# Gate projections moved one round later each, in a fused attention and quantized feed-forward layer

### Which function is being tuned?

```python
h = layernorm(x) * (1 + ca) + sa                      # ca, sa, ga, cb, sb, gb: rows made from c
q, k, v = split(h @ w_qkv.T)                          # 16 heads of 8
q, k = rope_xpos(q, k)
scores = einsum('bhtd,bhsd->bhts', q, k) * 8 ** -0.5 * decay_mask
y = einsum('bhts,bhsd->bhtd', scores, v)
yn = groupnorm(y) * gn_weight + gn_bias               # mean, variance of a head over all tokens
x = x + ga * ((silu(h @ w_gated.T) * yn) @ w_proj.T)
h = layernorm(x) * (1 + cb) + sb
x_scale = maximum(max(abs(h), axis=-1), 1e-6) / 127
x_q = clip(round(h / x_scale), -128, 127)
x = x + gb * ((x_q @ weight_q.T) * x_scale * weight_scale + bias)
```

### Which lines change?

- The gate projection of group 0 leaves the stretch before round 1. Those of groups 0, 1 and 2 are now in rounds 1, 2 and 3, where those of 1, 2 and 3 were. That of group 3 goes to round 6, behind the scores of its second tile. ScalarE's `gate_in` and GpSimd's `gate_y` follow; `gate_y` of group 3 stands behind the splitting of the weights.
- In round 5, VectorE's `mask_scores` of the second tile moves ahead of the rotation (`rope`) of group 7's first tile.
- At the end, VectorE's `finish` of group 3 moves behind `inverse` of group 5 (first tile) and between `scale` and `inverse` of group 7 (second tile); `finish` of group 4 and `unbias_second` move ahead of the two `add_bias`.
- Two `keep_warm` matmuls behind `feed_forward(GROUPS - 3)` go.

```diff
@@ gpsimd, loop over the groups
-                if 1 <= g <= EARLY:
-                    gate_y(g - 1)
+                if 2 <= g <= EARLY:
+                    gate_y(g - 2)
...
             for k in range(3):
                 split_weights(k)
+            gate_y(EARLY - 1)
@@ scalar, loop over the groups
                 if 1 <= g < EARLY:
-                    gate_in(g)
+                    gate_in(g - 1)
+                if g == GROUPS - 1:
+                    gate_in(EARLY - 1)
...
-                if g == 0:
-                    gate_in(0)
@@ vector, round 5
                     prefix_v(g + 2, 0)
                     prefix_v(g + 2, 1)
+                    mask_scores(n + 1)
                     rope(g + 2, 0)
-                    mask_scores(n + 1)
                     rope(g + 2, 1)
@@ vector, the end
             absmax(last - 2)
-            finish(last - 4, 0)
             scale(last - 2)
             inverse(last - 2)
+            finish(last - 4, 0)
             modulate(last)
-            finish(last - 4, 1)
             absmax(last - 1)
             scale(last - 1)
             inverse(last - 1)
             absmax(last)
             scale(last)
+            finish(last - 4, 1)
             inverse(last)
+            finish(last - 3, 0)
+            finish(last - 3, 1)
+            unbias_second()
             add_bias(last - 1)
             add_bias(last)
-            unbias_second()
-            finish(last - 3, 0)
-            finish(last - 3, 1)
@@ tensor
                 if g >= 4:
-                    pe.wait_ge(g_ready, min(g - 3, EARLY))
+                    pe.wait_ge(g_ready, min(g - 3, EARLY - 1))
...
             def project_gate(g):
-                pe.wait_ge(ht_ready, min(g + 2, GROUPS - 1))
+                pe.wait_ge(ht_ready, g + 3 if g < EARLY - 1 else GROUPS - 1)
...
             project_qkv(2, 1)
-            project_gate(0)
             times_v(0, 1)
...
                     if g < EARLY:
-                        project_gate(g)
+                        project_gate(g - 1)
...
                     if g < EARLY:
-                        pe.wait_ge(g_ready, g + 1)
+                        pe.wait_ge(g_ready, g)
                     transpose_x(g + 3)
...
                     scores(g, 1)
+                    if g == GROUPS - 2:
+                        project_gate(EARLY - 1)
                     values_here(g)
...
                 if g == 3:
                     pe.wait_ge(ht_ready, GROUPS - 1)
+                    pe.wait_ge(g_ready, EARLY)
...
             feed_forward(GROUPS - 3)
-            keep_warm(2)
```

### What does the profiler show before the change?

How to read it: one execution, slowest core, us unless ns; L and a number is a source line. 1 busy time by engine, 2 the same in 40 slices (tenths; PEclk the granted TensorE clock), 3 DMA queues, 4 the chain that set the end, 5 groups by cost and what they waited for, 6 DMA issues and landing times.

```text
span 93.3 us, 4079 instructions
## 1 busy us (share of the span) xinstructions
PE 83.5 (89%) x1616; PEld 68.9 (74%) x1616; DVE 76.0 (81%) x254; ACT 55.3 (59%) x146; POOL 55.3 (59%) x93
## 2 busy tenths in 40 slices
PE   5977999999999999999899889989999999678760
PEld 5956759768779779777878668878799988457640
DVE  5688899879997997988989938588566979999980
ACT  0531891795881972972943914902427899998820
POOL 7663594197639639639841240594275899986600
PEclk9999999999999999999999999999999999999998
DMA  1999900127155136174056183720000000220233
GB/s 34 229 326 349 224 7 7 56 17 53 52 34 38 58 22 56 41 43 61 26 28 71 26 93 25 47 16 7 0 7 0 0 0 12 71 72 21 63 112 112
DMA packets 35952, 5.87 MB, mean 63 GB/s; under 512 B 29661, under 2 KB 35421, under 8 KB 35933
## 3 DMA queue, kind: packets, MB, share of 16 engines
q1 hardware_dynamic: 34708, 4.46, 30.5%
q10 hardware_dynamic: 1224, 1.15, 4.3%
HBM read 3.64 MB, written 1.97 MB: 60 GB/s over the span
## 4 chain that ended last, share of the span: by engine, by line
PE 46%; DMA 22%; SPq 7%; DVE 7%; ACT 5%; POOL 5%; issue 4%; DVEq 0%; ACTq 0%
PE pA L1092 9%; DMA VX<-values 8%; DMA values<-VB 7%; DMA CWmod<-wmod 7%; PE pQ L1033 6%; SPq L298 5%; PE pY L1105 4%; PE pY L1118 3%; POOL H L435 2%; PE pR L1072 2%; PE pQ L1046 2%; POOL rs L348 2%; DVE OUT L910 2%; PE pH L1021 1%; ACT Z L592 1%
## 5 line engine op out<-in xcount | busy, mean ns | idle before, releaser
L356 POOL TENSOR_TENSOR QK<-T 128x256 f32<-128x256 f32 x15 | 10.8, 728 | 14.4 <-DVE T L677 14.3
L1092 PE MATMUL pA<-QG,KX 128*128 128x128 f32 x128 | 17.8, 283 | 0.0
L528 ACT COPY QG<-pK 32x256 f32<-32x256 f32 x28 | 10.1, 362 | 10.8 <-PE pK L1058 10.3
L1092 PEld LDWEIGHTS pA<-QG,KX 128*128 128x128 f32 x128 | 15.5, 192 | 0.4
L514 ACT ACTIVATE KX<-pK,K 128x256 f32<-128x256 f32 x32 | 12.5, 477 | 0.5 <-PE pK L1141 0.4
L720 DVE TENSOR_TENSOR AM<-pA,K 128x512 f32<-128x512 f32 x16 | 10.9, 689 | 1.9 <-PE pA L1092 1.5
L1033 PE MATMUL pQ<-Wqkvg,HT 128*128 128x384 f32 x28 | 10.9, 490 | 0.0
L337 POOL TENSOR_SCALAR XN<-X,mv,rs 128x128 f32<-128x128 f32 x12 | 9.8, 826 | 0.6
L689 DVE TENSOR_TENSOR VB<-pQ,K 128x512 f32<-128x512 f32 x14 | 9.4, 682 | 0.0
L1105 PEld LDWEIGHTS pY<-AM,VX 128*32 128x32 f32 x480 | 5.3, 111 | 5.5 <-issue 4.0
L1000 PE MATMUL pA<-warm 128*128 128x128 f32 x46 | 8.1, 323 | 1.0 <-DVE warm L748 1.0
(11 more groups left out here) (178 smaller groups left out, 198.8 us busy)
## 6 DMA issues: line engine op xcount, KB each, us to landing
VX<-values SPq DMA_DIRECT2D x28, 32.0 KB, 3.0
out<-OUT SPq DMA_DIRECT2D x7, 128.0 KB, 1.8
values<-VB ACTq DMA_DIRECT2D x6, 128.0 KB
K<-consts SPq DMA_DIRECT2D x2, 256.0 KB, 5.7
X<-x SPq DMA_DIRECT2D x1, 512.0 KB, 7.7
X<-x SPq DMA_DIRECT2D x2, 128.0 KB, 3.0
Wqkvg<-wqkvg SPq DMA_DIRECT2D x1, 256.0 KB, 5.5
CWmod<-wmod SPq DMA_DIRECT2D x1, 256.0 KB, 6.1
```

The source lines that it names most:

```text
L356: pool.tensor_tensor(QK[:, g % 2, i, :], T1[:, n % 2, :], T2[:, n % 2, :], ALU.add).then_inc(qk_ready, 1)
L528: act.copy(QG[rows, b, q, :], pK[rows, 0:GW]).then_inc(qg_ready, 1)
L1092: ins = pe.matmul(pA[n % 2][:, P * m:P * m + P], KX[:, b, NJ * i + m, :, :].rearrange("p j s -> p (j s)"), QG[:, b, :, t], start=True, sto ...
```

### What were the times without the change?

| | us |
|---|---|
| median of 3 runs | 95.22 (95.06 to 95.37) |
| the profiled execution's own time | 95.14 |
| its span in the trace | 93.3 |
| PE busy | 83.5 (89%) |
| DVE busy | 76.0 (81%) |
| ACT busy | 55.3 (59%) |
| POOL busy | 55.3 (59%) |
| granted clock of TensorE, mean | 0.997 of full speed |

### What happened to the run time?

The kernel now needs 1.9% more time.

| | before | after |
|---|---|---|
| median, us | 95.3 (95.06 to 97.14, 4 runs) | 98.75 (96.53 to 100.98, 4 runs) |
| span of the profiled execution | 93.3 | 98.3 |
| DVE busy, us | 76.0 | 76.4 |
| PE busy, us | 83.5 | 85.1 |

The ratio of after to before is 1.0193, 95% interval 1.0131 to 1.0256: slower by 1.3 to 2.6%. The profiled execution of the kernel after took 100.22 us and is not in the ratio, which rests on 96.53 and 97.29 us; its trace carries only what other traces show too, unless said.

A forecast was written before the change was run, and what follows sets the result against it. TensorE's list bounds the rounds, group 7's values' trip from round 5, small steps of VectorE, ScalarE and TensorE the end. 0.43 + 0.2 = 0.63 us off 95.22 gives 94.6 us, range 94.1 to 95.2.

The forecast's parts named there:

- 0.43 us from a gate projection: Before round 1, at 19.79 us: group 0's gate projection stands on the chain; moving it takes 0.43 us off.
- 0.2 us from the end: At the end: about 0.25 us off ScalarE's start at 86.64 us, plus dummy matmuls gone; only 0.2 us kept of both.
- every later step shifts by up to 0.43 us: Rounds 1 to 3 keep one projection each, so all later steps, group 7's store too, come up to 0.43 us earlier.
- The rival that was too mild: Tail reordering delays VectorE's last steps about 0.5 us, values' trips swallow the 0.43 us: 95.7 us; chance of slower 0.10.
- A price of nothing: Round 6: group 3's gate projection falls into TensorE's wait for values under way from 52.46 to 62.9 us; no price.
- The mask, priced at nothing: Round 5: the mask placed earlier shortens that round but not the trip of group 7's values; counted as nothing.
- Group 7's values, on whose trip the forecast rested: From round 5 on their trip sets the end: stored at 52.46 us, loads landed at 62.9 us; earlier if TensorE is.

The follow-up runs named there:

- its second trace: The changed kernel run once more with no edit: 98.8 us median (97.06 to 101.52, 4 runs), ratio 1.0239; traced execution 98.29 us.
- the kernel with the shifted blocks: The kernel before with 18 tiny matmuls (72 instructions) put into an idle stretch of TensorE at 6.6 us: 97.84 to 101.94 us (4 runs), no ratio.

### Why was the prediction wrong?

It forecast 94.6 us by 0.43 us from a gate projection taken off TensorE's chain and 0.2 us from the end. The kernel became 1.9% slower (1.3 to 2.6%).

**The main cause.** Taking the projection of group 0 (0.43 us) off TensorE before round 1 is what made the kernel slower; in each of the four traces without this time a load of values then came 1.3 to 2.0 us late. With the gates alone moved the kernel is 1.3% slower (0.6 to 2.0%) and stops 1.31 us at 24.83 us for group 1's fourth load. With the whole change and a dummy matmul of 0.43 us in the old place the kernel is 1.0% over the one before (0.5 to 1.4%) instead of 1.9 or 2.4%, its executions in the ratio took 94.97 to 95.86 us instead of 96.53 to 98.29, and its trace has no late load. With a dummy of the same number of instructions but next to no time they took 96.13 to 96.88 us, and the trace has the stop. These runs show that TensorE's 0.43 us are at the root. That the time went into the late load rests on one trace of each kernel, two of the change. Those with the stop near 24.7 us are of executions of 100.22, 97.67 and 97.19 us, longer than those in the ratios; the trace with the load 2.0 us late, of 98.29 us, is in them.

**The step that failed: "every later step shifts by up to 0.43 us".** It failed twice. First, the chain of waits names one wait at each step, not the next one behind it. TensorE's next matmuls needed `XN` of group 3, a normalized x that GpSimd makes, which was ready at 20.70 us when TensorE came at 20.92 us: with the gate gone it was ready at 20.81 us, and TensorE started them at 20.91 us. Second, the values of a group go out to memory and come back, and TensorE can only gain what they allow: the loads of group 1's (issued by SyncE from 18.9 to 21.6 us) go back to a store of 15.4 us, ahead of the removed projection, so they could not come earlier with TensorE. They came later: with the gates alone moved the fourth issue took 1.53 us instead of 0.67, and the packets, done by 23.7 us before, ran on to 25.6 us (25.4 to 25.6 in the three traces), beside ScalarE's store for the next group. The forecast took the rounds up to round 5 for TensorE's list alone; the chain of the kernel before leaves TensorE between them too, for the store and the loads of group 4 (start us, us):

```profile
35.26 3.28 DMA values<-VB
...
40.60 3.89 DMA VX<-values
```

**The rival that was too mild.** For the slower end the prediction let the trips of the values swallow the 0.43 us and the new order of the end cost about 0.5 us, and put it at 95.7 us. It had no term for a load that gets longer. In three traces with the gate's time gone group 1's load cost 1.3 to 1.4 us; in a fourth group 2's cost 2.0 us. Where it falls differs from execution to execution; that one falls is what the four have in common.

**A price of nothing, in part wrong.** The gate projection of group 3, moved into round 6, was to fall into TensorE's wait for group 7's values. In both traces of the change and in that of the gates alone it stands on the chain of waits with its 0.43 us (at 63.09, 60.80 and 60.14 us), as TensorE came late into this round; in those with either dummy it does not. What it costs in time no run separates.

**How the load gets longer: shown in part.** In all eight traces together 224 load issues were read: 71 had a fetch of TensorE's code running in their first 0.67 us, and 25 of these took over 1.1 us; of the other 153, 7 did. So a fetch goes along with a long issue, and does not force one. In the three traces with the stop near 24.7 us the fetch began between 20.98 and 21.23 us, within 0.06 us of the fourth load's issue; with no stop it began at 21.52 us in the kernel before, 0.55 us into the issue, and at 22.56 us with the full dummy. With the mask and the end alone changed it began at 22.09 us, and that fourth issue took 1.23 us with no fetch on it. In one more trace of the change it fell on the issue too (20.72 us against 20.74, and the issue took 1.41 us), but that load came in time and group 2's was the late one. The load was late where its packets began behind the first of the store (23.55 to 23.73 us, the store's at 23.16 to 23.35), and in time where they began ahead of it (22.91 against 23.38 us). That the fetch holds the issue up, and the store then the load, is argued from this; tiny matmuls put in at 7 us to move the fetch alone cost time of their own, and the fetch met another load. The Trainium skill's "DMA: Bandwidth & Descriptors", in "Issuing engines are not separate DMA queues", says that DMAs of different issuing engines run on the same 16 DMA engines and interleave. The trace agrees: 1035 packets of loads and 118 of the store ran in the same 2.25 us.

**The end: a wrong size, 0.2 us where there was none.** Reordering VectorE's steps was to bring group 6's inverse forward by 0.25 us. With the mask and the end alone changed the stretch from the first copy of x to VectorE's last step took 21.25 us instead of 21.12. The `scale` step before the inverse ended with GpSimd's addition in both orders: at 84.57 against 84.54 us and 86.20 against 86.16 in the new one, at 85.03 against 85.01 us in the old. The finishing step had filled time that was idle anyway. The Trainium skill's "SBUF — State Buffer", in "Who interferes with whom", says that a `tensor_scalar` can enter a mode of VectorE in which it blocks on a GpSimd instruction, and the trace agrees: begun in the midst of a GpSimd instruction the step took 0.46 us, and 0.16 us where it began 0.05 us ahead of the end of one (at 77.38 us).

**The mask, priced at nothing.** VectorE's masking of scores, placed earlier in round 5, took away a wait of 0.47 us of TensorE. Group 7's values, on whose trip the forecast rested, came 0.5 us earlier in that trace, but their store had already left 0.33 us earlier, ahead of the mask. The four executions of that kernel took 94.85 to 101.26 us, so no gain can be claimed.

**What stays open.** What the rest of the changed kernel costs beyond the 1.3% of the gates alone (the intervals overlap); why the kernel with the full dummy is still 0.5 to 1.4% over before; and why the times of one kernel lie so far apart (94.12 to 102.45 us for the kernel before).

### What carries over to other kernels?

Before work is taken off the engine that leads the chain, look at every operand of its next few steps and note by how much each was early; the gain can't be more than the smallest of these margins, whatever duration is removed. Where a transfer lands with little slack, changing the time of an engine that does not issue it can still lengthen it; here its packets fell behind the first ones of a store. Measure the transfer's landing, not only its start. A step in front of another that is blocked anyway can be free; here moving it brought nothing.

### What did the runs show of the hardware?

TensorE's code comes in blocks by a queue of its own (13 packets of 16 KB, 0.21 MB, in before and after). The stops between matmuls of a series with no semaphore are read here as TensorE at the end of a block before the next is in. Their places bear this out: counted in TensorE's records of weight loads and matmuls, those below stand at 2241, 1217, 1985 and 3009, whole multiples of 256 records apart. In the first trace of the change the fetch ran from 55.73 to 56.65 us and TensorE went on at 58.04 us; in its second trace from 35.07 to 36.03, going on at 37.43; in the kernel with the shifted blocks from 47.27 to 48.69, going on at 50.13, and from 65.66 to 66.59, going on at 67.85. So it goes on 1.3 to 1.4 us after the fetch's end, and the stops were 2.23, 0.77, 0.70 and 1.94 us. The kernel before has such a stop too, of 0.34 us, ending at 54.70 us, 1.6 us after a fetch. The Trainium skill's "Runtime: NRT & Kernel Launch", in "Instruction fetch mechanics", has the code stream in blocks of 16 KiB, the cost of a crossing being mostly hidden. The block size agrees with the packets here. With 13 fetches no trace has more than two of these stops of over 0.15 us, so the cost was hidden at most crossings, but not at these, all in series of small matmuls (32 columns of weights).
